# Relu of the squared-ReLU epilogue: from ScalarE into VectorE's drain of the bank

### What is the reference?

```python
def _reference_tuple_inner(x, W_r, W_k, W_v, mu_r, mu_k):
    x_prev = jnp.concatenate([jnp.zeros((B, 1, C), x.dtype), x[:, :-1, :]], axis=1)
    xr = mu_r * x + (1.0 - mu_r) * x_prev
    xk = mu_k * x + (1.0 - mu_k) * x_prev
    r = jax.nn.sigmoid(jnp.einsum('btc,dc->btd', xr, W_r))
    k = jnp.einsum('btc,dc->btd', xk, W_k)
    k_act = jnp.square(jax.nn.relu(k))
    out = r * jnp.einsum('btc,dc->btd', k_act, W_v)
...
xn = _layernorm(x, axis=-1)
x = x + attention(xn, W_kqv, W_o) + ffn(xn, W_r, W_k, W_v, mu_r, mu_k)
```

### Which lines change?

In the epilogue of the W_k projection, VectorE's copy out of the PSUM bank becomes a maximum with 0.0 that drains the same bank into the same slice of `call`; the ScalarE instruction that applied Relu in place is dropped. VectorE squares the slice in place as before.

```diff
             def relu_epi(fco, bk, bkey):
-                A("V", lambda e, fco=fco, bk=bk: e.tensor_copy(
-                    call3[:, fco, :], bank(bk)),
+                A("V", lambda e, fco=fco, bk=bk: e.tensor_scalar(
+                    out=call3[:, fco, :], in0=bank(bk),
+                    scalar1=0.0, scalar2=None, op0=OP.max),
                   reads=[bkey], writes=["call"])
-                A("S", lambda e, fco=fco: e.activation(
-                    call3[:, fco, :], call3[:, fco, :], AF.Relu),
-                  reads=["call", "consts"], writes=["call"])
                 return A("V", lambda e, fco=fco: e.tensor_tensor(
                     out=call3[:, fco, :], in0=call3[:, fco, :],
                     in1=call3[:, fco, :], op=OP.mult),
```

### Where does the old version spend its time?

How to read it: one execution, slowest core, us unless ns; L and a number is a source line. 1 busy time by engine, 2 the same in 40 slices (tenths; PEclk the granted TensorE clock), 3 DMA queues, 4 the chain that set the end, 5 groups by cost and what they waited for, 6 DMA issues and landing times.

```text
span 3205.1 us, 33211 instructions; the slowest of 8 cores (3162.3 to 3205.1 us)
## 1 busy us (share of the span) xinstructions
PE 2288.3 (71%) x8232; PEld 786.0 (25%) x8232; DVE 1241.9 (39%) x2429; ACT 1385.3 (43%) x2793; POOL 101.9 (3%) x125
## 2 busy tenths in 40 slices
PE   1475667677686878877886657677777688688787
PEld 0131231122222223212232213222232223222232
DVE  5344563345432343222335455434443334422122
ACT  0033205550475614675731430454226653266774
POOL 0110010000000000000000000000000000000000
PEclk9787588768887787558798758876778778756687
DMA  3695061104300033000024104310241102410000
GB/s 72 92 172 105 7 164 47 40 1 112 86 27 34 1 101 91 27 7 33 1 89 109 60 0 120 91 47 1 87 98 34 40 1 73 92 33 7 27 1 27
DMA packets 83743, 180.67 MB, mean 56 GB/s; under 512 B 5592, under 2 KB 50792, under 8 KB 81512
## 3 DMA queue, kind: packets, MB, share of 16 engines
q0 software_dynamic: 49120, 56.77, 11.4%
q1 hardware_dynamic: 34448, 121.78, 11.2%
HBM read 153.23 MB, written 31.59 MB: 58 GB/s over the span
## 4 chain that ended last, share of the span: by engine, by line
PE 53%; DVE 20%; ACT 9%; issue 9%; DMA 8%; POOL 1%; DVEq 0%; ACTq 0%; POOLq 0%; SPq 0%
PE ps L476 13%; PE ps L688 11%; PE ps L701 9%; PE ps L569 5%; PE ps L761 4%; ACT attn L580 3%; PE ps L612 3%; DMA qtil<-call 3%; PE ps L593 3%; DVE call L395 2%; DMA ktil<-call 2%; DVE srowt L738 2%; PE ps L377 2%; ACT p L711 2%; DMA wbuf<-wkqvt 1%
## 5 line engine op out<-in xcount | busy, mean ns | idle before, releaser
L711 ACT ACTIVATE p<-ps 128x512 bf16<-128x512 f32 (+3 forms) x1280 | 588.7, 533 | 466.5 <-PE ps L701 465.1
L580 ACT ACTIVATE attn<-ps 128x128 bf16<-128x128 f32 (+11 forms) x384 | 331.9, 864 | 862.7 <-DVE ps L575 661.4
L688 PE MATMUL ps<-p,vtok 128*65 128x512 bf16 (+3 forms) x1280 | 482.9, 414 | 103.2 <-DVE p L718 46.7
L701 PE MATMUL ps<-qtil,ktil 65*128 65x512 bf16 (+3 forms) x1280 | 420.4, 426 | 49.7 <-DMA qtil<-augh 49.7
L476 PE MATMUL ps<-xrk,wbuf 128*128 128x512 bf16 x1024 | 334.6, 459 | 119.0 <-DVE xrk L459 55.3
L377 PE MATMUL ps<-xn,wbuf 128*128 128x512 bf16 x1024 | 260.8, 403 | 146.8 <-DVE qtil L403 104.3
L718 DVE TENSOR_TENSOR p<-p,tri 128x128 bf16<-128x128 bf16 x512 | 109.2, 225 | 574.4 <-ACT p L711 567.8
L569 PE MATMUL ps<-ktil,qtil 64*128 64x512 bf16 (+3 forms) x768 | 234.4, 397 | 83.6 <-ACT attn L580 56.9
L688 PEld LDWEIGHTS ps<-p,vtok 128*65 128x65 bf16 x1280 | 161.0, 126 | 410.3 <-issue 381.1
L604 ACT ACTIVATE attn<-ps 128x640 bf16<-128x640 f32 (+3 forms) x128 | 110.6, 864 | 285.2 <-PE ps L612 233.3
L701 PEld LDWEIGHTS ps<-qtil,ktil 65*128 65x128 bf16 x1280 | 137.7, 112 | 225.8 <-issue 175.2
(11 more groups left out here) (97 smaller groups left out, 1867.1 us busy)
## 6 DMA issues: line engine op xcount, KB each, us to landing
wbuf<-wtmp SPq DMA_DIRECT2D x196, 512.0 KB, 3.9
y<-outb POOLq DMA_DIRECT2D x8, 2048.0 KB, 7.8
wtmp<-wbuf SPq DMA_DIRECT2D x28, 512.0 KB, 7.4
ktil<-call POOLq DMA_DIRECT2D x32, 256.0 KB, 9.3
qtil<-call POOLq DMA_DIRECT2D x32, 256.0 KB, 9.0
outb<-x POOLq DMA_DIRECT2D x7, 1024.0 KB, 18.5
wbuf<-wkqvt POOLq DMA_DIRECT2D x12, 512.0 KB, 19.4
rsigt<-ropemaps SPq DMA_DIRECT2D x8, 512.0 KB, 4.0
```

The source lines that it names most:

```text
L580: A("S", lambda e, kext=kext, h=h, qtl=qtl, base=base: e.activation(attn[:][:, 0:kext], ps[:, 512 * base: 512 * base + kext], AF.Exp, scal ...
L688: A("T", lambda e, h=h, kti=kti, qs=qs, pb=pb, j=j, nkt=nkt: e.matmul(ps[0:65, 512 * (2 + j) + qs: 512 * (2 + j) + 512], vt_ap[:, 65 * H * ...
L701: A("T", lambda e, h=h, kti=kti, qs=qs, sbk=sbk: e.matmul(ps[:, 512 * sbk + qs: 512 * sbk + 512], kt_ap[0:65, T * h + 128 * kti: T * h + 1 ...
L711: A("S", lambda e, kti=kti, qs=qs, sbk=sbk, pb=pb: e.activation(p2[pb][:, qs:512], ps[:, 512 * sbk + qs: 512 * sbk + 512], AF.Exp, scale=0 ...
```

### How fast was the old version?

| | before |
|---|---|
| time, median of 2 runs | 3210.98 us (3203.42 to 3218.54) |
| profiled execution, time | 3206.68 us |
| profiled execution, span of the slowest core | 3205.1 us |
| spans of the eight cores | 3162.3 to 3205.1 us |
| granted TensorE clock, by core | 0.757 to 0.771 |
| TensorE matmul busy | 2288.3 us (71%) |
| ScalarE busy | 1385.3 us (43%) |
| VectorE busy | 1241.9 us (39%) |
| chain that ended last, by engine | PE 53%, DVE 20%, ACT 9%, issue 9%, DMA 8% |

### Did it help?

Faster: a run takes 2.3% less time than it did.

| | before | after |
|---|---|---|
| time, median | 3207.35 us (10 runs) | 3139.61 us (11 runs) |
| ratio, with 95% interval | | 0.9766 (0.9736 to 0.9796) |
| profiled execution: time; span of the slowest core | 3206.68; 3205.1 us | 3138.3; 3136.8 us |
| mean span of the eight cores | 3183.6 us | 3121.6 us |
| TensorE matmul busy | 2288.3 us | 2247.8 us |

The trace of the changed kernel's slowest core lacks 84 of 8232 matmul records, so part of the drop in TensorE's busy time in the table is missing records; on the six cores with all records the mean fell from 2262 to 2233 us.

The account below looks back on a forecast made before the run. The prediction held that TensorE waits for an epilogue only at one hand-over per 512-token block. Savings of 12 us there and 7 us in second and third blocks sum to 19 us, giving 3192 us, range 3170 to 3209.

Parts of the forecast that it names:

- Most of that wait is off the path: VectorE's 97.3 us of waiting for Relu before its squares: most of it was said not to delay the kernel.
- The drain costs nothing more: PSUM bank drain on VectorE: the maximum was to take 692 ns like the copy, so VectorE loses no time.
- The hand-over, 12 us: Next projection's first matmul waits for the last square, 30.6 us over 8 blocks: 1.5 us saved each, 12 us.
- I take 0.25 us each: Some 28 epilogues in the second and third blocks, where a late square holds the scores' bank: 7 us saved.
- Nothing is gained between hand-overs: Fourth block, TensorE busy 49.4 of 54 us at granted clock 0.56: no gain there between hand-overs.
- The clock of a third block falls: Rival: shifted order drops a third block's clock from 0.92 to 0.56, costing 34 us against 19 saved; 3226 us.

### Why was the prediction wrong?

The direction was right and the size was not: 3192 us forecast with a range from 3170 to 3209, 3139.61 us measured.

**The main cause of the outcome** is the way from VectorE to ScalarE and back, not the Relu's work. ScalarE took its instructions in order, so a Relu of 0.62 us queued behind exponentials of up to 1.45 us, and VectorE, also in order, stood 97.3 us in 64 waits, 1.52 us each. Behind VectorE's square stood the mask addition, behind that the next exponential, behind that the scores' bank, and TensorE idled for it; in the fourth blocks these gaps also kept TensorE's clock down. With ScalarE's 39.6 us put back as a Relu that nothing waits for, the kernel took 3131.9 us (0.9746 of before, 0.9699 to 0.9793), as fast as the changed one. With only the way put back, by a Relu of 8 columns and 0.20 us, it took 3187.12 us (0.9924, 0.9888 to 0.9961), about two thirds of the gain gone. "Most of that wait is off the path" therefore failed: of VectorE's 97.3 us 6.7 were left, and the row-sum passes of a core became 70.7 us shorter.

Where these 70.7 us lay, by the two traces (means of cores, eight blocks), against the forecast:

| | forecast | measured |
|---|---|---|
| TensorE's wait for the last square (hand-over) | 12 us | 18.6 us |
| W_k projection of the second and third blocks, without that wait | 7 us | 11.4 us |
| W_k projection of the fourth blocks, without that wait | 0 us | 15.9 us |
| W_v projection, behind the hand-over | no term | 26.0 us, 13.5 of it in the fourth blocks |

The first blocks' W_k projection (-1.5 us) and the rest make up the difference.

**The drain costs nothing more**: right. The maximum takes 692 ns as the copy did.

**The hand-over, 12 us**: the mechanism was right, the size was not. On the slowest core TensorE's wait there fell from 30.6 to 11.9 us, 19 us in place of 12, 18.7 / 8 = 2.3 us per block and not 1.5. With the maximum in the last epilogue alone the kernel took 3188.84 us (0.9916, 0.9882 to 0.9951), so this place was worth 27 us, with an interval from 16 to 38; its wait fell by 16 us in that run, and the W_v projections of the fourth blocks behind it gave another 9.4 us at a higher granted clock (0.74 before, 0.90 there).

**"I take 0.25 us each" for the second and third blocks, 7 us**: the mechanism was right, a late square holding mask, exponential and bank, but one price was guessed for two kinds of block, and the sum was 11.4 us. At the higher clock (the six cores with all matmul records) TensorE's idle time per chunk of the projection fell from 0.73 to 0.02 us in the third blocks, but only from 0.11 to 0.00 in the second. There the squares came 3.46 us apart before and 2.87 after, while TensorE ended its chunks 2.85 and 2.74 us apart: the squares fell behind, and the lateness was paid at the hand-over. The timeline of one epilogue of the third block would have shown the price: 1.79 us of VectorE waiting, then 1.30 us of TensorE.

**"Nothing is gained between hand-overs" in the fourth blocks**: the step that failed most. These blocks gave 33.8 of the 70.7 us, and without the hand-over's own wait (4.3 us) 29.5. One window of the slowest core, TensorE busy at the lower level, was taken for a property of the stage. It was a consequence. At the lower level the epilogue indeed cost nothing (6.84 us per chunk before, 6.96 after); at the higher it cost 5.98 - 4.51 = 1.47 us, with TensorE idle for 1.71 us per chunk before and 0.62 after, and before the change the higher level did not last: in the first sequence's fourth block six of the eight cores had it from 74 to 76 us into the pass, about when the first W_k chunk was drained, and had lost it by 100 us, with the hand-over at 120 to 123 us; the other two had it for only 7 us of that projection. After the change the fourth blocks' W_k projection stood at 0.75 in place of 0.66 and the W_v projection at 0.98 in place of 0.74 (means of cores).

**The W_v projection had no term**: none of its own instructions changed, and its time still fell by 26.0 us. Its granted clock rose in the third blocks too, from 0.81 to 0.93, where 7.2 of these us lie. That the clock is the cause was tried in the fourth blocks alone; for the others it is read from the traces.

That the clock answered to TensorE's gaps is shown by filling them in the kernel before, epilogues untouched: with useless matmuls in the fourth blocks' W_k projection its granted clock went from 0.66 to 0.84 and it got shorter, 59.1 to 57.2 us, but then in most passes met the hand-over at the higher level and idled 4.0 us there, and the W_v projection fell to 0.67; total 0.9984 of before. With the hand-over filled as well the W_v projection ran at 0.94, 36.9 us in place of 42.1. That is 10.4 us over two sequences, out of 13.5 that the change won there, so most of this part is the clock. How the gain of the fourth blocks' W_k projection divides between chain and clock was not separated.

The Trainium skill's page "TensorE: Matmul & The Clock Gate", section "A second HAM failure mode: psum-queue depth-cycling", tells of a kernel in which frequent short idles of TensorE between groups of matmuls made its clock go back and forth. The filled kernel agrees, 0.66 to 0.84 with the epilogues untouched.

**"The clock of a third block falls", 3226 us**, the strongest way to the other side: it did not cost the time. The granted clock of the third blocks' W_k projection did go down a little, from 0.85 to 0.81 (means of cores), but the projection was 6.8 us shorter per pass, and in the W_v projection behind it the clock rose from 0.81 to 0.93.

The Trainium skill's page "ScalarE: Activation LUTs", section "Rules for kernel authors", advises VectorE for relu, because it is up to about three times faster per element in bf16. The advice held here, the reason did not decide it: the time per element was neither saved on VectorE (692 ns either way) nor missed on ScalarE (the run with a Relu that nothing waits for).

### What carries over to other kernels?

In this kernel an instruction on a second engine in the middle of a first engine's chain cost the queue that it joined, not its own length: count the first engine's wait (here 1.52 us for 0.62 us of work) and follow it through everything that stands behind it in program order, and into the next stage, where lateness that has piled up is paid. Where an engine shows full at its lower clock, ask what kept it from the higher one before writing that nothing can be gained there, and look at more than one core. Filling one gap with useless work and leaving the next gave nothing (0.9984); taking the late squares away at one place alone did give a part (0.9916 in the last epilogue, 0.9857 in the other seven).

### What did the runs show of the hardware that was not expected?

- More matmuls took less time: 144 in place of 128 in one projection, busy 38.71 in place of 42.69 us on core 0, with the granted clock at 0.86 in place of 0.71.
- Equal idle times had unequal sequels. With useless matmuls in the W_k projection TensorE came into most of the fourth blocks' hand-overs at the higher level and idled 4.0 us; the W_v projection behind them took 40.3 to 50.6 us. With the maximum in the first seven epilogues alone the idle time was as long, and it took 40.4 to 40.8 us in all sixteen passes. What sets the two apart is open.
- A Relu of 128x8 on ScalarE took 203 ns, and the wait of VectorE that it caused was almost five times as long, 0.96 us.
